# One gather per expert from an on-chip lookup, one stage for router and experts, and a new reading order of the gated delta's products

## The chip, the cores and the metric

The kernel runs on one core of a Trainium2 chip (trn2). The metric is device time in microseconds of one execution of the whole program, the median of the runs shown. TensorE (PE), VectorE (DVE), ScalarE (ACT), GpSimd (POOL) and SyncE (SP) run their own instruction lists side by side and meet at semaphores.

## What is computed

The reference is a small hybrid model on 4 sequences of 256 tokens with 256 channels, in float32. Seven residual steps follow one another: linear attention, a ternary feed-forward, softmax attention, the same feed-forward, windowed attention, a mixture of experts, a gated delta rule, and the mixture of experts again. The change touches the two mixtures and the gated delta:

```python
x = x + _L1_ffn_ref(_layernorm(x), ...)      # mixture of experts, 16 experts, 4 per token, 1024 tokens
x = x + _L1_attn_b_ref(_layernorm(x), ...)   # gated delta, 16 key heads, 32 value heads
x = x + _L1_ffn_ref(_layernorm(x), ...)      # the mixture again, the same weights

scores = softmax(x @ gate_w.T); topk_w, topk_i = top_k(scores, 4); topk_w /= topk_w.sum(-1) + 1e-20
rank = position of a pick among all picks of its expert, in order of tokens   # kept while rank < CAP = 128
gact = silu(xg @ w_gate[e]); eout = (gact * (xg @ w_up[e])) @ w_down[e] * weight
y[token] += eout                              # sum over the token's kept experts
shared = silu(x @ sw_gate) * (x @ sw_up) @ sw_down
```

Each expert takes at most 128 tokens. With 1024 x 4 picks over 16 experts some 256 ask for each, so about half of the picks are dropped. The gated delta is a recurrence over the 256 steps of a sequence for each head, which the kernel solves in chunks of 128 steps, two per sequence.

## The kernel before

The whole program is one launch. `build` runs the parts one after another; each part opens a `stage` (line 98), a block in which the engines meet only at semaphores, and ends it with a barrier of all engines. The residual stream `resid`, the normed rows `normed` and their transposes `normed_t` stay on chip. 1024 tokens are 8 tiles of 128.

**`fill_queues` (287).** In the linear attention, SyncE writes empty rows to two DRAM arrays of expert queues (`queue_rows`, 2 MB each) and zeros to four DRAM arrays of token sums.

**`mixture_of_experts` (872), first stage.** SyncE loads eight experts' weights. TensorE makes the router's logits (L330 by the helper `token_major`), VectorE does the softmax, takes the best eight of each token (L939, L942), marks the four chosen experts and adds them to `picks`; TensorE counts picks ahead of each token with two matmuls against constants (L916, L917); VectorE turns that into a row number for each pick (L962 to L973), out of range when the expert is full. ScalarE copies the normed rows four times into `sent`, and VectorE writes each row's token number and share beside it.

**Second stage.** GpSimd scatters `sent` to `queue_rows` by 32 indirect DMAs (L997). SyncE waits for all of them and loads each expert's queue back (L1014). Jobs 0 to 7 are the shared expert on the 8 tiles, jobs 8 to 23 the 16 experts. TensorE's list is a software pipeline: in step j it transposes the next expert's rows (`turn_queue`, L1032), makes gate and up of job j (`gate_and_up`, L1048), transposes the product of job j - 1 (`turn_mid`, L1057) and makes the down product of job j - 2 (`down`, L1070). The first transposes of rows stand ahead of job 7. ScalarE takes Tanh of half the gate, VectorE makes SiLU and the product of it with two operations (L1126, L1128). ScalarE scales an expert's output by the shares (L1114), and GpSimd adds it to the token sums in DRAM by an indirect DMA that accumulates (L1005). Even experts add to one array, odd ones to the other; in each array an add waits for the one before it (`sums_done`), so there are two chains of eight. Then SyncE reads both arrays back (L1022, eight reads) and VectorE adds them to `resid` (L1140, L1141).

**`gated_delta` (1235).** One loop runs over 16 heads, each with two value heads v = 0, 1. In one turn of it every engine works on `this` head h (solving), `front` head n = h + 1 (projection, convolution, grams) and `ahead` head h + 2. The order of each engine's work in a turn is written out by hand (from L1655 on for TensorE, L1845 for ScalarE, L2055 for VectorE). What the change touches: TensorE's `level5_m` (L1576, matmuls at L1544), `norm_sums` (L1466, matmuls at L1471), and the products of the solved inverse (all matmuls at L1621): `w0`, `k_state`, `out0`, `w1`, `q_state`, `out1`. VectorE's `scale_w0` (L1959) scales w0 into `z0`, which `out0` reads; ScalarE's `behind` (L1773) scales the same w0 by other factors into `z0_behind`, which `k_state` and `q_state` read. Before, `behind` waits for `z0_done` of VectorE:

```python
def scale_w0(h, v):                                  # VectorE
    dve.wait_ge(w0_ready, 2 * h + v + 1)
def behind(h, v):                                    # ScalarE
    act.wait_ge(z0_done, 2 * h + v + 1)
for v in range(2):                                   # VectorE's order in a turn
    if this:
        scale_w0(h, v)
    if front:
        accumulate_decay(n, v)
```

After that VectorE has `use_gram` (L1979, which needs both decays), `what_is_left` (L1988), four more `use_gram`, `scale_w1` (L1995, read by `out1`) and `add_state` (L2002).

## Time and profile before

| | |
|---|---|
| time, median of 3 runs | 1771.38 us (1765.42 to 1773.38) |
| the profiled execution | 1776.94 us, its span 1775.2 us |
| TensorE busy, mean granted clock | 1459.7 us (82%), 0.916 |
| VectorE busy | 1183.3 us (67%) |
| ScalarE busy | 858.2 us (48%) |
| GpSimd busy | 329.2 us (19%) |
| first mixture of experts | 378.1 to 521.5 us |
| gated delta with its gates and norm | 521.5 to 1612 us |
| second mixture of experts | 1625.2 to 1769.1 us |

A row of a timeline begins with the start in us from the start of the span and the duration in us; then engine, line, operation, what is written and read, the shapes (partitions x elements), and in brackets how long the engine stood idle before it and what ended that. "x8" is a run of eight instructions in one row. PE is matmuls, whose ends are modelled; PEld is the loading of weights, which is left out here. The granted clock is a share of TensorE's full clock: 1.00 is 2.4 GHz and 0.50 is 1.2 GHz.

### The profile page before, as it was taken

To read this page: it belongs to the slowest core of one execution; us is meant where nothing else is said; L and a number is where in the kernel's file an instruction comes from. 1 tells how busy PE (TensorE), PEld (TensorE's weight loads), DVE (VectorE), ACT (ScalarE), POOL (GpSimd) and SP (SyncE) were. 2 spreads that over 40 slices of the span, in tenths; PEclk is the share of its full clock that TensorE was granted. 3 is DMA by queue.
4 is the path that set the end of the run, shared out by engine and by line. 5 is a ranking of instruction groups with operands and counts; after the bars stand their busy time and mean duration, and the time that the engine had idled before them with its cause. 6 is when DMAs were issued, how large, how long until landed. Compare 5 with 4: busy or idle time off the path is not lost. (4 is left out here: it accounts for less than half of the span.)

```text
span 1775.2 us, 34801 instructions
## 1 busy us (share of the span) xinstructions
PE 1459.7 (82%) x13384; PEld 1070.7 (60%) x13384; DVE 1183.3 (67%) x2885; ACT 858.2 (48%) x2495; POOL 329.2 (19%) x212
## 2 busy tenths in 40 slices
PE   6679778856934799999999999999999999955683
PEld 6544443444722476776777677677767767754473
DVE  4559648852235777886887888788888778834322
ACT  1136326521311475674676567566656756642131
POOL 1126426606230101101100110110111011010623
PEclk9799989968866899998999999999999999986887
DMA  8100000031641122212202211220221122013155
GB/s 298 66 1 1 1 0 1 1 98 49 164 77 54 26 54 61 49 25 61 54 20 63 65 18 56 61 55 19 62 65 18 56 61 54 7 20 95 51 147 118
DMA packets 172303, 99.97 MB, mean 56 GB/s; under 512 B 112505, under 2 KB 164262, under 8 KB 169835
## 3 DMA queue, kind: packets, MB, share of 16 engines
q1 hardware_dynamic: 164459, 89.31, 18.3%
q0 software_dynamic: 7680, 8.44, 2.8%
q8 instruction: 107, 1.75, 0.4%
q14 instruction: 57, 0.47, 0.1%
HBM read 72.85 MB, written 29.07 MB: 57 GB/s over the span
## 5 line engine op out<-in xcount | busy, mean ns | idle before, releaser
L1927 DVE SCALAR_TENSOR_TENSOR gd_fm<-banks,gd_taps,gd_fm 128x1020 f32<-128x1020 f32 (+2 forms) x192 | 244.2, 1273 | 34.0 <-ACT gd_fm L1732 29.4
L1461 PE MATMUL banks<-normed_t,weights 128*128 128x512 f32 x512 | 241.6, 611 | 15.3 <-PEq L110 8.1
L1913 POOL TENSOR_TENSOR gd_att_t<-gd_gram_q,gd_decay 128x1024 f32<-128x1024 f32 x32 | 75.0, 2367 | 922.9 <-DVE gd_sol L2046 922.9
L1461 PEld LDWEIGHTS banks<-normed_t,weights 128*128 128x128 f32 x512 | 95.5, 194 | 114.1 <-issue 100.3
L330 PE MATMUL banks<-weights,normed_t 128*128 128x256 f32 (+2 forms) x704 | 154.4, 378 | 5.3 <-PEq L110 5.3
L330 PEld LDWEIGHTS banks<-weights,normed_t 128*128 128x128 f32 x704 | 133.8, 207 | 21.8 <-issue 6.9
L1737 ACT ACTIVATE gd_fm<-gd_fm 128x1024 f32<-128x1024 f32 x64 | 68.1, 1064 | 137.4 <-DVE gd_fm L1927 137.4
L864 ACT ACTIVATE soft_probs<-banks,soft_shift 128x128 f32<-128x128 f32 (+1 forms) x256 | 104.0, 427 | 62.6 <-DVE soft_shift L794 62.0
L1732 ACT ACTIVATE gd_fm<-banks,gd_taps 128x1024 f32<-128x1024 f32 x64 | 71.1, 1111 | 92.4 <-PE banks L1461 92.0
L1532 PE MATMUL banks<-gd_w_out_head,gd_spare 128*128 128x256 f32 x512 | 113.3, 379 | 2.6 <-ACT gd_spare L1836 2.6
L1532 PEld LDWEIGHTS banks<-gd_w_out_head,gd_spare 128*128 128x128 f32 x512 | 97.1, 190 | 22.3 <-issue 9.9
L1126 DVE SCALAR_TENSOR_TENSOR moe_tanh<-moe_tanh,banks 128x176 f32<-128x176 f32 (+1 forms) x48 | 19.2, 399 | 131.5 <-ACT moe_tanh L1098 131.5
L666 POOL TENSOR_TENSOR soft_probs<-soft_probs,soft_recip 128x1024 f32<-128x1024 f32 x48 | 90.9, 1894 | 79.5 <-DVE soft_recip L809 43.8
L997 POOL DMA_INDIRECT queue_rows<-moe_sent,moe_to_row x64 | 62.5, 976 | 166.0 <-POOLq L110 93.1
L221 PE MATMUL banks<-consts,normed 128*128 128x128 f32 x128 | 29.0, 419 | 75.3 <-DVE normed L212 75.3
L1621 PE MATMUL banks<-gd_z_behind,gd_cross 128*128 128x128 f32 x512 | 66.6, 278 | 19.5 <-ACT gd_z_behind L1776 19.5
L1621 PEld LDWEIGHTS banks<-gd_z_behind,gd_cross 128*128 128x128 f32 x512 | 62.1, 192 | 29.8 <-ACT gd_z_behind L1776 26.1
L1815 ACT ACTIVATE gd_spare<-gd_core 128x128 f32<-128x128 f32 x256 | 75.2, 296 | 7.6 <-DVE gd_core L2002 7.6
L1499 PE MATMUL banks<-gd_fm 128*128 128x512 f32 x128 | 70.1, 632 | 3.7 <-DVE gd_a_t L1979 3.7
L221 PEld LDWEIGHTS banks<-consts,normed 128*128 128x128 f32 x128 | 25.8, 222 | 78.4 <-DVE normed L212 67.1
L1967 DVE TENSOR_TENSOR_SCAN gd_decay<-gd_decay,rows 128x1024 f32<-128x1024 f32 x32 | 72.9, 2280 | 0.0
L237 ACT ACTIVATE normed_t<-banks 128x512 f32<-128x512 f32 x24 | 13.0, 594 | 122.4 <-PE banks L221 122.4
(274 smaller groups left out, 3353.1 us busy)
## 6 DMA issues: line engine op xcount, KB each, us to landing
gd_decay<-decay_rows SPq DMA_DIRECT2D x16, 1024.0 KB, 5.0
moe_w_gu<-in_expert_gu SPq DMA_DIRECT2D x32, 352.0 KB
weights<-in_qkvz SPq DMA_DIRECT2D x16, 512.0 KB, 3.8
moe_w_down<-in_expert_down SPq DMA_DIRECT2D x32, 176.0 KB
token_sums<-consts SPq DMA_DIRECT2D x4, 1152.0 KB, 12.3
queue_rows<-consts SPq DMA_DIRECT2D x2, 2064.0 KB, 12.6
moe_queue<-queue_rows SPq DMA_DIRECT2D x32, 129.0 KB, 2.2
moe_summed<-token_sums SPq DMA_DIRECT2D x16, 256.0 KB, 4.5
```

What stands on the lines that cost most here:

```text
L330: ins = pe.matmul(out, act_t[:, k, tile * P:(tile + 1) * P], w[:, k, :], start=(k == 0), stop=(k == halves - 1))
L666: pool.tensor_tensor(mine, mine, spread(recip[:, u % DEPTH, 0:nh], [P, nh, 1024 // nh]), ALU.mult).then_inc(normalised, 1)
L864: ins = act.activation(probs[:, u % DEPTH, h * w:(h + 1) * w], flat[:, h * w:(h + 1) * w], ACT.Exp, scale=0.25, bias=shift[:, u % DEPTH, h ...
L1461: ins = pe.matmul(ps[:, 4 + 2 * (b % 2) + n, :], w_qkv[:, kk, b * P:(b + 1) * P], c.normed_t[:, kk, n * 512:(n + 1) * 512], start=(kk == 0 ...
L1499: ins = pe.matmul(ps[:, bank, :], fm[:, K, 2 * s * P:(2 * s + 1) * P], fm[:, 0:2, s * SEQ_LEN:(s + 1) * SEQ_LEN], start=True, stop=True)
L1532: ins = pe.matmul(ps[:, t // 2, (t % 2) * DM:(t % 2 + 1) * DM], spare[:, v, t * P:(t + 1) * P], wo[:, v, :], start=(v == 0), stop=(v == 1))
L1621: ins = pe.matmul(four(bank)[:, s, :], left_of(s), right_of(s), start=True, stop=True)
L1732: act.activation(fm[:, b, :].rearrange("p (s n) -> p s n", n=SEQ_LEN), by_seq(4 + 2 * (b % 2)), ACT.Copy, scale=taps[:, h, b, TAPS - 1:TAP ...
L1815: act.activation(spare[:, v, t * P:(t + 1) * P], core[:, v, t, :], ACT.Square, accum_out=sumsq[:, v, t:t + 1]).then_inc(core_squared, 1)
L1913: pool.tensor_tensor(att[:, v, :, :], gram_q[:, :, :], decay[:, v, :, :], ALU.mult).then_inc(att_ready, 1)
L1927: ins = dve.scalar_tensor_tensor(out=to[:, :, back:], in0=by_seq(4 + 2 * (b % 2))[:, :, 0:SEQ_LEN - back], scalar=taps[:, h, b, TAPS - 1 - ...
L1967: dve.tensor_tensor_scan(steps, steps, starts[:, :], 0.0, ALU.mult, ALU.add).then_inc(decay_ready, 1)
```

## The change

In the mixture of experts, router and experts share one stage. The normed rows go to DRAM once (`normed_rows`, 1024 rows and one row of zeros). For each expert VectorE compares the place of every pick with the numbers 0 to 127 and so makes a one-hot matrix in bf16 (`mark`); TensorE multiplies it by the tokens' numbers (in two bf16 parts) and shares (in three), eight matmuls of 5 columns for one expert (`look_up`, four experts at a time); VectorE sums the parts into token numbers and shares (`know_slots`). GpSimd gathers each expert's rows straight from `normed_rows` by one indirect DMA. The order of the jobs is shared tiles 0 to 6, experts 0 and 1, shared tile 7, experts 2 to 15. The rows' transposes go into the other half of the bank of the down product. SiLU comes from ScalarE's own function, and VectorE makes one product. The reads of the even sums no longer wait for the odd chain.

In the gated delta ScalarE's `behind` waits for `w0_ready` and VectorE's `scale_w0` for `behind_done`; VectorE's first `accumulate_decay` goes ahead of both scalings, two `silu` of ScalarE go behind both `behind`, `out0` drops a wait, and `norm_sums` goes between the two `level5_m`.

```diff
@@ linear attention: fill_queues becomes fill_sums
+    sp.dma_start(normed_rows[TILES * P:TILES * P + 1, :], zeros[0:1, :]).then_inc(c.filled, 16)
@@ mixture_of_experts
+    order = [(False, t) for t in range(AHEAD)] + [(True, 0), (True, 1), (False, AHEAD)] + [(True, e) for e in range(2, EXPERTS)]
+            def _(sp):
+                sp.dma_start(normed_rows[0:TILES * P, :].rearrange("(t p) d -> p t d", p=P), c.normed[:, :, :]
+                             ).then_inc(rows_written, 16)
+                for e in range(DEEP):
+                    load_expert(e)
+                for e in range(DEEP, EXPERTS):
+                    sp.wait_ge(down_ready, step_of[e - DEEP] + 1)
+                    load_expert(e)
+                for b in range(2):
+                    sp.wait_ge(sums_done[b], 16 * EXPERTS // 2)
...
+            def _(pool):
+                def gather(g):
+                    pool.wait_ge(slots_known, g + 1)
+                    for e in range(g * GROUP, (g + 1) * GROUP):
+                        pool.indirect_dma_start(
+                            out=rows[:, e, :], out_offset=None, in_=normed_rows,
+                            in_offset=bass.IndirectOffsetOnAxis(ap=token[:, e:e + 1], axis=0)).then_inc(gathered[e], 16)
...
+                pool.wait_ge(c.filled, c.filled_total)
+                pool.wait_ge(rows_written, 16)
+                gather(0)
+                gather(1)
+                gather(2)
+                add_to_tokens(0)
+                gather(3)
+                for e in range(1, EXPERTS):
+                    add_to_tokens(e)
...
+                def look_up(g):
+                    pe.wait_ge(marked, (g + 1) * GROUP)
+                    if g:
+                        pe.wait_ge(slots_known, g)
+                    for i in range(GROUP):
+                        e = g * GROUP + i
+                        for t in range(TILES):
+                            ins = pe.matmul(found(g)[:, i, :], one_hot[:, e % (2 * GROUP), t, :], parts[:, t, e, :],
+                                            start=(t == 0), stop=(t == TILES - 1))
+                    ins.then_inc(looked_up, 1)
...
+                for j in range(jobs + 2):
+                    if j < jobs:
+                        gate_and_up(j)
+                    if j == 2:
+                        rank()
+                    if j in (4, 6, 8, 10):
+                        look_up(j // 2 - 2)
+                    if 1 <= j <= jobs:
+                        turn_mid(j - 1)
+                    if j >= 2:
+                        down_and_turn_rows(j - 2)
...
+                def mark(e):
+                    if e >= 2 * GROUP:
+                        dve.wait_ge(looked_up, e // GROUP - 1)
+                    wide = [P, TILES, P]
+                    dve.tensor_tensor(one_hot[:, e % (2 * GROUP), :, :], c.const("slot").unsqueeze(1).to_broadcast(wide),
+                                      spread(place[:, :, e], wide), ALU.is_equal).then_inc(marked, 1)
...
+                    if j == 0:
+                        pick()
+                    if j == 1:
+                        split_shares()
+                        place_picks()
+                    if 1 <= j <= EXPERTS // 2:
+                        mark(2 * j - 2)
+                        mark(2 * j - 1)
+                    if j in (3, 5, 7, 9):
+                        know_slots((j - 3) // 2)
@@ gated_delta
                 def out0(h, v):
                     pe.wait_ge(z0_done, 2 * h + v + 1)
-                    pe.wait_ge(behind_done, 2 * h + v + 1)
...
                     if this:
                         level5_m(h, 0)
+                    if front:
+                        norm_sums(n)
+                    if this:
                         level5_m(h, 1)
-                    if front:
-                        norm_sums(n)
...
                 def behind(h, v):
-                    act.wait_ge(z0_done, 2 * h + v + 1)
+                    act.wait_ge(w0_ready, 2 * h + v + 1)
+                    act.wait_ge(coef_ready, h + 1)
...
                 def scale_w0(h, v):
-                    dve.wait_ge(w0_ready, 2 * h + v + 1)
+                    dve.wait_ge(behind_done, 2 * h + v + 1)
...
-                    for v in range(2):
-                        if this:
-                            scale_w0(h, v)
-                        if front:
-                            accumulate_decay(n, v)
+                    if front:
+                        accumulate_decay(n, 0)
+                    if this:
+                        scale_w0(h, 0)
+                        scale_w0(h, 1)
+                    if front:
+                        accumulate_decay(n, 1)
```

## Rows read from the trace of the kernel before

**Rows 1.** Timeline of TensorE (start, duration, engine, line) in the first mixture of experts.

```profile
394.20 0.80 PE L916 MATMUL banks<-moe_picks,consts 128*128 128x128 f32 x2 [9.08 <-DVE moe_picks L957]
...
403.18 6.38 PE L1048 MATMUL banks<-weights,normed_t 128*128 128x352 f32 x16 [7.75 <-PEq L110]
...
414.37 2.53 PE L1048 MATMUL banks<-weights,normed_t 128*128 128x352 f32 x8
...
418.90 2.53 PE L1048 MATMUL banks<-weights,normed_t 128*128 128x352 f32 x8
...
447.99 0.69 PE L1032 MATMUL banks<-consts,moe_queue 128*128 128x128 f32 x2 [15.33 <-DMA moe_queue<-queue_rows]
...
462.60 0.39 PE L1032 MATMUL banks<-consts,moe_queue 128*128 128x128 f32 x2
462.82 1.36 PE L1048 MATMUL banks<-moe_w_gu,moe_queue_t 128*128 128x176 f32 x8
...
465.10 0.39 PE L1032 MATMUL banks<-consts,moe_queue 128*128 128x128 f32 x2
```

**Rows 2.** Timeline of GpSimd, the last of the 32 scatters of the first mixture.

```profile
443.81 0.97 POOL L997 DMA_INDIRECT queue_rows<-moe_sent,moe_to_row  x1 [0.30 <-issue]
```

**Rows 3.** Timeline of GpSimd, the odd chain's first and last scatter-add, and L1005's landings.

```profile
470.45 1.57 POOL L1005 DMA_INDIRECT token_sums<-moe_expert_out,moe_queue  x1 [0.92 <-ACT moe_expert_out L1114]
...
507.10 1.55 POOL L1005 DMA_INDIRECT token_sums<-moe_expert_out,moe_queue  x1 [0.35 <-issue]
DMA to landing us min/median/max: 3.7/3.8/7.2
```

**Rows 4.** Timelines of SyncE's queue and VectorE, the read-back of the sums.

```profile
510.94 3.96 SPq L1022 DMA_DIRECT2D moe_summed<-token_sums  x8
520.79 0.69 DVE L1141 TENSOR_TENSOR resid<-moe_summed,resid 128x512 f32<-128x512 f32 x1
```

**Rows 5.** Waits of TensorE, 560 to 1612 us: us in total, times, longest.

```profile
PE banks L1621 <- ACT gd_z_behind L1776: 19.5, 16, 1.2
PE banks L1544 <- ACT gd_xy L1755: 5.6, 9, 1.0
```

**Rows 6.** Busy time by stretch: stretch, length, PE, PEld, DVE, ACT, POOL, PEclk, DMA share, GB/s.

```profile
378.00:385.10 7.10, 6.96 (x32) 6.90 (x32) 0.00 (x0) 0.00 (x0) 0.00 (x0) 0.50 0.84 230
412.00:433.00 21.00, 20.67 (x94) 15.42 (x92) 7.22 (x15) 5.15 (x10) 16.12 (x17) 1.00 0.21 71
```

**Rows 7.** Timeline of TensorE, 64 small matmuls of the gated delta.

```profile
1003.04 1.14 PE L1544 MATMUL banks<-gd_yx,gd_a_t 64*64 64x32 f32 x64
```

**Rows 8.** Timeline of VectorE: a small operation, a product, two products of 128x1024.

```profile
402.14 0.17 DVE L973 SCALAR_TENSOR_TENSOR moe_to_row<-moe_full,moe_spot 128x8 uint32<-128x8 f32 x1
413.45 0.53 DVE L1128 TENSOR_TENSOR moe_mid<-banks,moe_tanh 128x352 f32<-128x352 f32 x1
1039.66 2.48 DVE L2008 TENSOR_TENSOR gd_core<-gd_core,normed 128x1024 f32<-128x1024 f32 x2 [0.53 <-ACT gd_spare L1815]
```

**Rows 9.** Timeline of ScalarE, the table load ahead of the second mixture.

```profile
1625.17 1.28 ACT L922 ACT_TABLE_LOAD   x1 [0.60 <-PEq L110]
```

**Rows 10.** Timeline of TensorE in two heads: w0 of v = 1, out1, norm sums.

```profile
1024.22 1.05 PE L1621 MATMUL banks<-gd_v_tm,weights 128*128 128x128 f32 x8
1036.33 2.00 PE L1621 MATMUL banks<-gd_z,gd_att_t 128*128 128x128 f32 x16
1074.90 1.06 PE L1471 MATMUL banks<-gd_spare,consts 128*32 128x512 f32 x8
```

**Rows 11.** Timelines of VectorE and ScalarE in that head: both scalings, scale_w1, behind.

```profile
1023.55 0.69 DVE L1961 TENSOR_TENSOR gd_z<-banks,gd_coef 128x512 f32<-128x512 f32 x1 [2.97 <-PE banks L1621]
1026.36 0.66 DVE L1961 TENSOR_TENSOR gd_z<-banks,gd_coef 128x512 f32<-128x512 f32 x1
1035.55 1.28 DVE L1995 TENSOR_TENSOR gd_z<-banks,gd_coef_neg 128x512 f32<-128x512 f32 x2
1027.06 1.14 ACT L1776 ACTIVATE gd_z_behind<-banks,gd_coef_behind 128x128 f32<-128x128 f32 x4 [1.34 <-DVE gd_z L1961]
```

More of the change, by code:

```diff
@@ L284, in load_and_normalise, with fill_sums @@
     c.background_total = 16 * 3
[L287 to L289 removed]
+def fill_sums(sp, c, sums, normed_rows):
+    zeros = c.const("zeros")
     sp.wait_ge(c.background, c.background_total)
[L291 to L294 removed]
+    sp.dma_start(normed_rows[TILES * P:TILES * P + 1, :], zeros[0:1, :]).then_inc(c.filled, 16)
     for rows in sums:
@@ new lines, in mixture_of_experts @@
+        picks, place = sb("picks", [P, TILES, EXPERTS]), sb("place", [P, TILES, EXPERTS])
+        share, rest = sb("share", [P, TILES, EXPERTS]), sb("share_rest", [P, 2, TILES, EXPERTS])
+        parts = sb("parts", [P, TILES, EXPERTS, PARTS], BF16)
+        one_hot = sb("one_hot", [P, 2 * GROUP, TILES, P], BF16)
+        token_f, token, slot_share = sb("token_f", [P, EXPERTS]), sb("token", [P, EXPERTS], U32), sb("slot_share", [P, EXPERTS])
+        rows, rows_t = sb("rows", [P, EXPERTS, DM]), sb("rows_t", [P, 3, 2, P])
@@ L979, in mixture_of_experts @@
+        silu, mid, mid_t = sb("silu", [P, 2, SHARED]), sb("mid", [P, 2, SHARED]), sb("mid_t", [CHUNK, 2, 4, P])
         expert_out = sb("expert_out", [P, RING, DM])
-        summed = sb("summed", [P, SEQS, 2, 2, DM])
-        width = [SHARED if j < TILES else INTER for j in range(jobs)]
-        scattered, sums_done = c.software_dma.pop()
-        with stage(nc, "own_dve", "queue_turned", "queue_copied", "gu_ready", "tanh_ready", "mid_ready",
+        summed = sb("summed", [P, 2, SEQS, 2, DM])
@@ L984, in mixture_of_experts @@
+        gathered, sums_done = c.software_dma.pop()
+        with stage(nc, "own_dve", "logits_ready", "shifted", "exp_done", "picks_ready", "ranks_ready", "marked", "looked_up",
+                   "slots_known", "rows_written", "queue_copied", "gu_ready", "silu_ready", "mid_ready",
                    "mid_turned", "mid_copied", "down_ready", "down_read", "out_copied", "combined",
-                   *[f"queue_loaded{e}" for e in range(EXPERTS)], *[f"sums_back{s}" for s in range(SEQS)],
-                   *[f"w_loaded{b}" for b in range(DEEP)]) as (
@@ L1025, in _, with rank @@
+                pool.wait_ge(c.filled, c.filled_total)
[7 more added lines that the diff above has]
+                    add_to_tokens(e)
             @block.tensor
             def _(pe):
-                def turn_queue(e):
-                    pe.wait_ge(queue_loaded[e], 16)
-                    if e:
-                        pe.wait_ge(queue_copied, e)
-                    for kk in range(2):
-                        ins = pe.transpose(ps[:, 7, kk * P:(kk + 1) * P], queue[:, e, kk * P:(kk + 1) * P],
-                                           c.const("ident"))
-                    ins.then_inc(queue_turned, 1)
+                def rank():
+                    pe.wait_ge(picks_ready, 1)
+                    flat = picks[:, :, :].rearrange("p t e -> p (t e)")
+                    pe.matmul(rank_cols, c.const("excl"), flat, start=True, stop=False)
+                    for back in range(1, TILES):
+                        ins = pe.matmul(rank_cols[:, back * EXPERTS:], c.const("ones"), flat[:, 0:(TILES - back) * EXPERTS],
+                                        start=False, stop=(back == TILES - 1))
+                    ins.then_inc(ranks_ready, 1)
@@ L1080, in _ @@
                     if j >= 2:
[L1081 removed]
+                        down_and_turn_rows(j - 2)
             @block.scalar
             def _(act):
[L1085 to L1092 removed]
+                act.wait_ge(shifted, 1)
+                act.activation(logits[:, :, :], logits[:, :, :], ACT.Exp).then_inc(exp_done, 1)
+                for j in range(jobs + 2):
                     if j < jobs:
@@ new lines, in place_picks @@
+                def place_picks():
+                    dve.wait_ge(ranks_ready, 1)
+                    own(dve.scalar_tensor_tensor(out=place[:, :, :], in0=picks[:, :, :], scalar=-65536.0,
+                                                 in1=rank_cols.rearrange("p (t e) -> p t e", t=TILES),
+                                                 op0=ALU.mult, op1=ALU.add))
+                def mark(e):
[4 more added lines that the diff above has]
+                                      spread(place[:, :, e], wide), ALU.is_equal).then_inc(marked, 1)
@@ new lines, in _ @@
+                    if j == 0:
[8 more added lines that the diff above has]
+                        know_slots((j - 3) // 2)
+                for b in range(2):
+                    for s in range(SEQS):
+                        dve.wait_ge(sums_back[b * SEQS + s], 16)
+                        if not b and not s:
+                            dve.wait_ge(down_read, TILES)
+                        if b:
+                            dve.wait_ge(combined, s + 1)
+                        to = c.resid[:, 2 * s:2 * s + 2, :]
+                        dve.tensor_tensor(to, summed[:, b, s, :, :], to, ALU.add).then_inc(combined, 1)
```

330 lines of the change are left out of this document (141 added, 189 removed).

## The prediction

> **What bounds the kernel now.** I read the clock and busy shares by stretch first, then the timelines of each engine in the first mixture-of-experts stage (378 to 521.5 us; the second, 1625 to 1769 us, repeats it), then the waits and one head of the gated delta. In the expert stage TensorE stands still twice. From 385.1 to 394.2 us and again to 403.2 VectorE alone works out who goes where; TensorE's 9.08 us wait for the picks is in [rows 1]. Then GpSimd issues 32 scatters at 0.97 + 0.30 us each, the last at 443.81 [rows 2]. TensorE has seven shared tiles to fill that time and then waits 15.33 us for the first expert's rows, at 447.99 [rows 1]. After that an expert costs TensorE 2.50 us (462.60 to 465.10) and a shared tile 4.53 us (414.37 to 418.90). The end of the stage is set by GpSimd: 16 scatter-adds in two chains, each add waiting for the one before it in its chain. The odd chain goes from 470.45 to 507.10, 7 intervals of 5.24 us, and its last add lands 3.8 us later [rows 3]. Reading the sums back and adding them takes from 510.94 to 521.48 [rows 4]. In the gated delta TensorE is nearly always busy, and its one regular stall is 19.5 us in 16 waits for z_behind [rows 5].
>
> **The expert stages, step by step.** The change takes out the scatter to DRAM, its reload, the second half of the routing on VectorE and a stage border. It adds a 1 MB write of the normed rows (early on SyncE's queue, ahead of the weights; 4 MB of scatters and reloads goes), a one-hot per expert on VectorE, four look-ups of 32 bf16 matmuls on TensorE, and 16 gathers on GpSimd. What sets the end is then this path, from the first stage's 378.1 us:
>
> 1. Logits, as before, to 385.1; TensorE's granted clock is 0.50 there [rows 6], the lower of its levels (1.2 GHz). It goes on at once with the shared tiles.
> 2. TensorE up to the end of the fourth look-up. Seven shared jobs whole: 7 x 4.53 = 31.7. The first two gate-and-ups took 6.38 us where later ones take 2.53, since the clock came up only then: 1.3 more. The eighth shared job's gate-and-up: 2.5. Two experts whole and the third's row transposes and gate-and-up, 2 x 2.50 + 0.22 + 1.36, with 0.2 for one more pair of transposes: 6.8 [rows 1]. Ranks: 8 matmuls at 0.11 (two transposes in 462.60 to 462.82): 0.9.
> 3. The look-ups, four of 32 pairs of weight load and matmul, bf16, 5 columns. No row shows them. Above: 0.11 us for a 128x128 pair in fp32 [rows 1], 3.5 a look-up. Below: 64 pairs of 64x64 in 1.14 us [rows 7], 0.6 a look-up. The weights have the transposes' shape, so I take 2.5 near that end: 10.0 in all.
>
> The sum of 2 and 3 is 53.2, so the last look-up ends at 438.3. The Trainium skill (TensorE: Matmul & The Clock Gate, Back-to-back issue gap) gives about 81 ns for a sustained pair at 128 columns, by which a look-up would be an estimated 2.6 us and the stage 0.4 us longer. No run here shows it yet.
>
> 4. Three small VectorE operations (0.17 each and their gaps, 0.65 [rows 8]), then GpSimd: 0.92 to start [rows 3], the last four gathers at 1.27, 0.3: the second add can start at 445.2. It stands behind those gathers in GpSimd's queue; this is the new wait, and the odd chain hangs on it.
> 5. Seven intervals at 5.24: 481.9. The last add lands at 485.7. TensorE is done before, near 475 (438.3, the eighth shared job's rest 2.0, 13 experts' rest at 2.5 and a drain of 2), so the chain decides, not TensorE.
> 6. Read-back: the even sums are read and added while the odd chain ends, so half of 10.5 remains and one add: 6.0. End 491.7 against 521.5: 29.8 less. Twice: 59.6.
>
> Costed at nothing, with the cover. (a) VectorE's routing: picks needed 9.1 us after the logits before (394.2), and TensorE reaches the ranks after two gate-and-ups, a turn and a third gate-and-up, 385.1 + 6.38 + 4 x 0.11 + 2.53 = 394.5; a wait of under 1 us is left. (b) Sixteen one-hots: 128x1024 at 1.24 [rows 8], two per job. With one product of 0.53 and a residual add of at most that, VectorE needs 3.5 of the 4.53 us of a shared job; at over 1.7 us each they would lead. (c) The first gathers: TensorE needs expert 0's rows a job and a turn and a down product after the look-up, 4.53 + 2.0 = 6.5 us; VectorE, GpSimd's start and one gather take 0.65 + 0.92 + 0.97 and a landing. Scatter landing and reload together took 4.2 (443.81 to 447.99), so the landing is less: covered. (d) SiLU in place of Tanh and two products: one VectorE operation of the size of a product (0.53 [rows 8]) fewer a job, off TensorE's path. It adds activation-table loads: Exp to SiLU in both stages, SiLU to Exp before the gates. A load is 1.28 us [rows 9] and stands beside TensorE's first gate-and-up or the gates' projections; uncovered, 3 x 1.28 = 3.8. The Trainium skill (ScalarE: Activation LUTs, What ACT_TABLE_LOAD costs) speaks against the change here: each switch is said to cost about 2.66 us, the load and a drain; uncovered that would be an estimated 8 us. The trace shows the 1.28, not the drain. (e) Filling DRAM early loses 4 MB of queue rows in a stage that doesn't wait for it: 0. Constants grow by 134 columns, 69 KB: under 0.3 us at the start if at all.
>
> **The gated delta.** Now: the first products w0 of the second value head end at 1025.27 [rows 10]; VectorE scales head 0 (1023.55), scans a decay, scales head 1 (1026.36), and only then ScalarE makes z_behind (1027.06, 1.14 us) and TensorE goes on [rows 11]. After: ScalarE reads w0 first, 1025.3 to 1026.45, and TensorE's 1.2 us wait is gone. But VectorE scales head 1 behind that, at 1026.5 instead of 1026.36. The decay scan moved ahead fills VectorE's idle time before 1023.55, yet the second scan, 16 uses of the grams, the left products and the second scaling still follow head 1's scaling without a gap (1026.36 to 1035.55 and on), and out1 needs the first of them: TensorE started out1 at 1036.33, some 0.1 us after it was ready. So the wait moves from z_behind to out1 and returns 0.1 later: -0.1 us a head. What is left is the norm sums (1.06 us, [rows 10]) put between the two level-5 products, where TensorE waited for ScalarE's copies: 5.6 us in 9 waits, the others booked as issue gaps of like length [rows 5]; some 0.6 a head. The conv taps that they need end before the first of the two products does, in the heads that I read. Net 0.5 x 16 = 8 us, between a loss of 2 (only the 0.1) and the full 19.5 + 10 = 29.
>
> **Sum.** 59.6 + 8 = 67.6 us. The profiled execution takes 1776.9 (span 1775.2), 0.3% over the median of the runs, 1771.4; the saving is taken off the median: **1704 us**.
>
> **Rivals.** *The chains don't hold back the gated delta*: VectorE regains slack that I don't see, and the whole 29 us come: 1683. For it: the wait is regular, 16 times 1.2. Against: out1's start at VectorE's heels. *The expert stage is more crowded than summed*: gathers, weights and scatter-adds share the DMA engines, so an interval is 6 instead of 5.24 (landings went to 7.2 [rows 3]), 5 us a stage; look-ups at 3.5 us, 4 a stage; in all 1722. *Slower than before*: TensorE's clock isn't granted. It stayed at 0.50 through 7 us of logits in which TensorE was busy 6.96 [rows 6], and rose only in dense 352-column work; the look-ups are narrower than the logits and stand among the shared tiles, the very work that raised it. At half clock the 86 us of TensorE work after the logits (51.9 to the last look-up, 2.0 and 32.5 behind it) become 172; the stage would end near 385.1 + 172 + 12 = 569, 48 us later than now instead of 30 earlier, and the kernel would take about 1771 + 95 - 8 = 1858. It decides from the point at which TensorE's end moves from 475 to past the chain's by 30 us, so with some 40 of the 86 us at the lower level. Against: each look-up has 2 us or more of dense matmuls on both sides, and the clock stood at 1.00 through all of 412 to 433 with ScalarE and VectorE waits between [rows 6]. *The change doesn't remove the serial part*: VectorE holds TensorE up job by job; with one-hots at 2.5 us a job is 6 us, 8 x 1.5 = 12 us a stage: 1728.
>
> **Chances.** Forecast 0.62; full gain in the gated delta 0.12; crowded or VectorE-bound expert stages 0.21; lower clock 0.05. The range takes the look-ups at 0.6 us and intervals of 4.4 (landing 3.8 and issue) below, -13 a stage, and the crowded case with no gain in the gated delta above: 1677 to 1733. A measurement of this kernel can tell about 0.5% from no change; nearly every case but the lower clock is far beyond that: faster 0.94, same 0.02, slower 0.04.
>
> **What would show it.** Right: TensorE busy without a long gap from the logits to the last expert; a look-up's 32 matmuls in about 2.5 us; first add near 436, second behind four gathers near 445; stage end near 492, 114 us after its start; no wait for z_behind, a new wait of TensorE for VectorE's second scaling ahead of out1, and a head of 62.3 us instead of 62.8. Wrong: a granted clock near 0.5 in the shared tiles, TensorE waiting for the marks or for the gathered rows, GpSimd's adds spaced by more than 6 us, or a head shorter by over 1.5 us.

## The result and the profile after

The changed kernel takes **1693.89 us** (median of four runs, 1686.41 to 1696.29) against 1769.93 for the kernel before on the same chip: a ratio of 0.9563, 95% interval 0.9534 to 0.9591. Forecast were 1704 in a range of 1677 to 1733. Its profiled execution took 1694.53 us (span 1692.6) against 1776.94 (1775.2), so the two traces differ by 82.6 us where the medians differ by 76.

The four stretches of the traces add up to that difference. A stretch of a mixture goes from the first logits matmul to the next norm's first matmul, in the second mixture to the end of the span. The gated delta lies between them.

| stretch, us | before | after | difference | forecast |
|---|---|---|---|---|
| up to the first logits | 378.1 | 380.3 | +2.1 | 0 |
| first mixture | 150.6 | 114.6 | -36.0 | -29.8 |
| gated delta, from its norm to the next logits | 1096.5 | 1085.9 | -10.6 | -8 |
| second mixture | 150.0 | 111.9 | -38.1 | -29.8 |

The first row is not the change's: in the twelve further kernels below, with this same front, the first logits start between 375.3 and 381.0.

TensorE's timeline of the first mixture after the change (start, duration, engine, line) answers [rows 1]:

```profile
380.26 6.98 PE L324 MATMUL banks<-weights,normed_t 128*128 128x16 f32 x32 [1.76 <-PEq L107]
387.07 6.98 PE L997 MATMUL banks<-weights,normed_t 128*128 128x352 f32 x16
...
396.69 0.38 PE L968 MATMUL banks<-moe_picks,consts 128*128 128x128 f32 x2
396.92 1.63 PE L970 MATMUL banks<-moe_picks,consts 128*128 128x112 f32 x14
398.40 0.62 PE L1006 MATMUL banks<-consts,moe_mid 128*88 128x128 f32 x4
...
407.49 0.95 PE L981 MATMUL banks<-moe_parts,moe_one_hot 128*128 128x5 bf16 x32
408.30 0.62 PE L1006 MATMUL banks<-consts,moe_mid 128*88 128x128 f32 x4
...
433.24 0.95 PE L981 MATMUL banks<-moe_parts,moe_one_hot 128*128 128x5 bf16 x32
434.04 0.62 PE L1006 MATMUL banks<-consts,moe_mid 128*88 128x128 f32 x4
...
468.73 1.90 PE L1025 MATMUL banks<-moe_w_down,moe_mid_t 88*128 88x256 f32 x8
...
494.85 3.68 PE L218 MATMUL banks<-consts,normed 128*128 128x128 f32 x16 [24.22 <-DVE normed L209]
```

The bracketed waits for picks and for the first expert's rows are gone; from 387 to 470 TensorE has no gap, and its granted clock is 1.00 from 394 to 459 (stretches below). A look-up of 32 matmuls is followed 0.81 us after its start (407.49 to 408.30), not 2.5.

GpSimd's timeline, answering [rows 2, 3]: the first add (expert 0, of the even chain), the first of the last four gathers, then adds of the odd chain (experts 1, 3, 7, 9 and 15). Below it are the read-back on SyncE's queue and, by VectorE's timeline, the last adds to `resid`, answering [rows 4]:

```profile
433.75 1.62 POOL L949 DMA_INDIRECT token_sums<-moe_expert_out,moe_token  x1 [0.30 <-issue]
435.68 0.99 POOL L941 DMA_INDIRECT moe_rows<-normed_rows,moe_token  x1 [0.30 <-issue]
...
440.73 1.62 POOL L949 DMA_INDIRECT token_sums<-moe_expert_out,moe_token  x1 [0.30 <-issue]
...
446.59 1.57 POOL L949 DMA_INDIRECT token_sums<-moe_expert_out,moe_token  x1 [2.34 <-DMA token_sums<-moe_expert_out,moe_token]
...
459.13 1.56 POOL L949 DMA_INDIRECT token_sums<-moe_expert_out,moe_token  x1 [1.05 <-DMA token_sums<-moe_expert_out,moe_token]
...
463.54 1.56 POOL L949 DMA_INDIRECT token_sums<-moe_expert_out,moe_token  x1 [0.88 <-DMA token_sums<-moe_expert_out,moe_token]
...
476.60 1.56 POOL L949 DMA_INDIRECT token_sums<-moe_expert_out,moe_token  x1 [0.83 <-DMA token_sums<-moe_expert_out,moe_token]
```

```profile
478.00 4.52 SPq L933 DMA_DIRECT2D moe_summed<-token_sums  x8
```

```profile
483.60 4.08 DVE L1179 TENSOR_TENSOR resid<-moe_summed,resid 128x512 f32<-128x512 f32 x6 [0.20 <-DMA moe_summed<-token_sums]
```

The odd chain takes 35.87 us for seven intervals: 18.4 for the three up to 459.13, which stand beside the weights' loading, and 17.5 for the four behind it. The stretches by time show that (columns as in [rows 6]; DMA share and GB/s come last), and an add lands 5.4 us after its issue in the first of these two stretches and 3.7 in the second (medians):

```profile
380.00:387.20 7.20, 6.94 (x33) 6.97 (x33) 0.69 (x2) 0.00 (x0) 0.00 (x0) 0.50 0.85 258
394.00:459.00 65.00, 65.00 (x476) 55.73 (x475) 35.10 (x68) 23.15 (x60) 28.59 (x23) 1.00 0.47 133
440.70:459.10 18.40, 18.40 (x120) 17.00 (x118) 2.72 (x8) 9.67 (x29) 9.44 (x6) 1.00 0.87 222
459.10:476.60 17.50, 11.53 (x71) 10.18 (x69) 1.36 (x4) 6.79 (x19) 12.46 (x8) 0.90 0.48 60
```

In the gated delta, TensorE's waits (us in total, times, longest) answer [rows 5]:

```profile
PE banks L1659 <- DVE gd_z L2033: 10.8, 15, 0.7
PE banks L1537 <- DVE gd_a_t L2017: 10.2, 16, 3.5
PE banks L1582 <- ACT gd_xy L1792: 0.6, 1, 0.6
PE banks L1659 <- ACT gd_z_behind L1814: 0.3, 1, 0.3
```

The 19.5 us for z_behind are gone. In their place stand 10.8 ahead of out1 and some 6.7 in 15 waits of 0.44 ahead of the fifth gram (`gram(n, 4)`, which waits for the first `use_gram`; the expectations below call it the third). The single 3.5 is in the prologue and was there before too.

### The profile page after: what moved, and what is told of

It reads as the page before. It is cut to its first block and busy times, and to the rows that moved or that the text cites. A ratio compares the mean times of both kernels' runs of the same rounds, so it can differ in the third digit from the quotient of the medians.

```text
span 1692.6 us, 35143 instructions
## 1 busy us (share of the span) xinstructions
PE 1460.1 (86%) x13664; PEld 1076.5 (64%) x13664; DVE 1192.4 (70%) x2825; ACT 848.6 (50%) x2490; POOL 302.5 (18%) x180
## 5 line engine op out<-in xcount | busy, mean ns | idle before, releaser
L1499 PEld LDWEIGHTS banks<-normed_t,weights 128*128 128x128 f32 x512 | 94.7, 192 | 109.9 <-issue 96.3
L1659 PE MATMUL banks<-gd_z,gd_att_t 128*128 128x128 f32 x512 | 63.9, 278 | 10.8 <-DVE gd_z L2033 10.8
L734 PEld LDWEIGHTS banks<-consts,soft_probs 128*128 128x128 f32 x384 | 41.8, 142 | 48.3 <-issue 44.5
L2017 DVE SCALAR_TENSOR_TENSOR gd_a_t<-banks,gd_coef_neg,gd_decay 128x128 f32<-128x128 f32 x256 | 68.9, 342 | 1.8
L785 DVE TENSOR_REDUCE soft_top<-banks 128x4 f32<-128x1024 f32 (+1 forms) x48 | 58.6, 1221 | 15.5 <-PE banks L723 11.4
```

Of the source, the lines that this page charges most:

```text
L1499: ins = pe.matmul(ps[:, 4 + 2 * (b % 2) + n, :], w_qkv[:, kk, b * P:(b + 1) * P], c.normed_t[:, kk, n * 512:(n + 1) * 512], start=(kk == 0 ...
L2017: ins = dve.scalar_tensor_tensor(out=a_t[:, t, v, :], in0=bank[:, at:at + P], scalar=coef_neg[:, h % 2, t, v:v + 1], in1=decay[:, v, t, :] ...
```

## The experiments

The 95% intervals of these medians reach some 0.3% to either side, about 5 us. Where an edit is worth less than about twice that, I go by stretches of the trace. For the gated delta that is the time of one head: the start of ScalarE's scaling of v (gd_v_tm) in the second and in the fifteenth head, over 13. Two rows show how it is read, of the changed kernel: (1429.97 - 627.58) / 13 = 61.72.

```profile
627.58 4.19 ACT L1861 ACTIVATE gd_v_tm<-banks,gd_k_norm 128x128 f32<-128x128 f32 x16
...
1429.97 4.19 ACT L1861 ACTIVATE gd_v_tm<-banks,gd_k_norm 128x128 f32<-128x128 f32 x16
```

### The gated delta in parts

**moe_only**: the function `gated_delta` of the kernel before, all else as changed.

```diff
@@ gated_delta, every edit of the change undone
                 def behind(h, v):
-                    act.wait_ge(w0_ready, 2 * h + v + 1)
-                    act.wait_ge(coef_ready, h + 1)
+                    act.wait_ge(z0_done, 2 * h + v + 1)
...
```

> The changed kernel with the gated delta of the kernel before: only the expert stages are changed. From the two traces, the stretch from the end of the first expert stage to the second one's logits is 10.6 us shorter after the change (1085.9 against 1096.5), so this kernel should take 1693.9 + 10.6 = about 1704.5 us, and the rest of the gain (some 66 us against the kernel before) is the expert stages'. Rival: the 10.6 us are a difference between two executions (the profiled one of before lies 0.4% over its median) and not the edits'; then it takes 1694.

**reorder_only**: the norm sums go back.

```diff
                         level5_m(h, 0)
-                    if front:
-                        norm_sums(n)
-                    if this:
                         level5_m(h, 1)
+                    if front:
+                        norm_sums(n)
```

> The changed kernel with the norm sums put back behind both level-5 products; ScalarE still reads w0 first. Theory: the reading order alone moves a wait. In the traces TensorE's 19.5 us for z_behind go, and 10.8 us ahead of out1 and 6.7 us ahead of the third gram come, so it gains some 2 us of 10.6; the level-5 waits for ScalarE (5.6 us and like gaps) come back. Expected: 1693.9 + 8.5 = about 1702 us. Rival: the reading order carries the gain and the norm sums only swap places: 1694 to 1696.

**norms_only**: the reverse; waits, scans and SiLU as before, and only the norm sums moved. (Of the two `silu` behind both `behind`, the second stood there before the change too.)

```diff
@@ gated_delta of the kernel before
                         level5_m(h, 0)
-                        level5_m(h, 1)
                     if front:
                         norm_sums(n)
                     if this:
+                        level5_m(h, 1)
                         level5_xy(h, 0)
```

> The changed kernel with the gated delta of before except that the norm sums stand between the two level-5 products: VectorE scales w0 first and ScalarE reads z0, as before. Theory: this move carries most of the gated delta's gain, 0.5 us a head; expected 1693.9 + 2 = about 1696 us, with TensorE's 19 us for z_behind back in the trace and no wait for z. Rival: the order of the readers carries the gain: 1702 to 1704.

| kernel | median us | a head, us | norm to logits, us |
|---|---|---|---|
| before | 1769.9 | 62.70 | 1096.5 |
| moe_only | 1704.7 | 62.41 | 1094.7 |
| reorder_only | 1704.6 | 62.32 | 1098.5 |
| norms_only | 1701.7 | 61.73 | 1088.3 |
| changed | 1693.9 | 61.72 | 1085.9 |

The head of 62.70 holds one of 67.9; without it the kernel before has 62.27. That of moe_only holds one of 64.9; without it moe_only has 62.20. TensorE's waits, the first two rows of norms_only, the others of reorder_only:

```profile
PE banks L1659 <- ACT gd_z_behind L1814: 18.7, 16, 1.2
PE banks L1537 <- DVE gd_a_t L2017: 4.9, 1, 4.9
```
```profile
PE banks L1537 <- DVE gd_a_t L2017: 11.6, 16, 4.9
PE banks L1659 <- DVE gd_z L2033: 10.8, 15, 0.7
PE banks L1582 <- ACT gd_xy L1792: 6.7, 12, 1.0
```

The reading order of w0, the edit that names this part of the change, gives nothing that these traces can tell: 0.1 us a head, or a loss of 0.1 without moe_only's long head, and no gain in the whole stretch (1098.5 against 1094.7). It turns one wait of 1.2 into two that make 1.16. Moving the norm sums gives 0.5 to 0.7 a head, takes the waits for gd_xy at L1582 down to 0.6 us and leaves the 18.7 us for z_behind where they were. The heads and waits bear out the theory. The medians alone don't: those of reorder_only and norms_only lie too close to tell them apart (0.9598 to 0.9646 and 0.9566 to 0.9635 of before), and the 1701.7 of norms_only is nearer to its rival (1702 to 1704) than to the 1696 expected. The expert stages alone are worth 67 us (1771.9 to 1704.7), the gated delta 11 by the medians. Six further kernels with the changed gated delta have 1088 to 1093 us in that stretch, 2 to 8 less than the two with the old one, so 10.6 is at the high end.

**scans_first**: the second decay scan ahead too.

```diff
                     if front:
                         accumulate_decay(n, 0)
+                        accumulate_decay(n, 1)
                     if this:
                         scale_w0(h, 0)
                         scale_w0(h, 1)
-                    if front:
-                        accumulate_decay(n, 1)
```

> The changed kernel with VectorE's second decay scan (2.28 us) also ahead of the two scalings of w0, where VectorE stands idle 1.68 and 1.07 us for ScalarE's reading. Theory: the waits that came in place of z_behind's, 0.72 us for z and 0.44 us for the third gram in a head, are VectorE running late by less than these 2.28 us; the scan is off its path, both waits go, and 15 heads give 1.15 x 15 = 17 us: about 1677 us. Rival: another wait takes their place (the first scaling comes 0.6 us later, and out0 or the third gram waits for a copy by ScalarE): 1690 to 1694.

Measured: 1675.88 us, 18 less by the medians; a head takes 60.08 instead of 61.72 in the traces. VectorE's rows of one head of the changed kernel show what the edit fills, and TensorE's waits of scans_first show both new waits gone (3.7 is the prologue's):

```profile
981.53 0.69 DVE L1999 TENSOR_TENSOR gd_z<-banks,gd_coef 128x512 f32<-128x512 f32 x1 [1.68 <-ACT gd_z_behind L1814]
983.29 0.69 DVE L1999 TENSOR_TENSOR gd_z<-banks,gd_coef 128x512 f32<-128x512 f32 x1 [1.07 <-ACT gd_z_behind L1814]
983.90 2.28 DVE L2005 TENSOR_TENSOR_SCAN gd_decay<-gd_decay,rows 128x1024 f32<-128x1024 f32 x1
```
```profile
PE banks L1537 <- DVE gd_a_t L2017: 3.7, 1, 3.7
```

The waits were VectorE's lateness. Of the 1.64 us a head the two waits are 1.16. The matmuls right behind a wait also took 0.1 longer each time (2.05 against 1.95 at out1). The last 0.3 stays open. The stretch from the norm to the logits is 1059.9 us long, 26 less than in the changed kernel; the two mixtures of this trace are 1.9 and 1.6 us longer. Whether the scan would bring as much with the old reading order, no run here shows.

### What sets the end of the expert stage

**add1_early**:

```diff
                 add_to_tokens(0)
+                add_to_tokens(1)
                 gather(3)
-                for e in range(1, EXPERTS):
+                for e in range(2, EXPERTS):
```

> The changed kernel with the second add put ahead of the last four gathers in GpSimd's queue. Theory (step 4 of the prediction): the odd chain hangs on these gathers; its first add starts when expert 1's output is there, at 436.9 instead of 440.73, so each stage ends 3.8 us earlier and the kernel takes 1693.9 - 7.6 = about 1686 us. Rival: the adds of 440 to 459 are paced by the weight loads beside them (odd intervals of 5.9 to 6.3 us until 459.13, of 4.4 after), so an earlier first add only waits longer for the next: 1692 to 1694.

Measured: 1694.90 us, no change. The add did come early, 56.6 us after the logits' start instead of 60.5, but the last one at 97.0 instead of 96.3. The gain is lost at the chain's next link: the add of expert 3 starts at 65.5 instead of 66.3. It couldn't gain more than 1.7, since in the changed kernel that expert's output is copied at 444.90 and its add starts at 446.59; and the four gathers, moved behind the second add, now stand ahead of the adds of experts 2 and 3. So the edit moves the gathers by one link of the chain; what the chain would be without them it doesn't show. The intervals from there to the last add make 31.5 us, 30.0 in the changed kernel.

**deep16**:

```diff
-    DEEP, RING, GROUP, PARTS = 8, 4, 4, 5
+    DEEP, RING, GROUP, PARTS = 16, 4, 4, 5
-        summed = sb("summed", [P, 2, SEQS, 2, DM])
+        summed = rows[:, :, :].rearrange("p (b s t) d -> p b s t d", b=2, s=SEQS)
```

> The changed kernel with buffers for all 16 experts' weights instead of 8, so that all weights are loaded ahead of the gathers and none beside the adds; the sums are read back into the buffer of the gathered rows to make room. Theory: the first three odd intervals (5.86, 6.28, 6.26 us) are long for the weight loads beside them and become 4.37 like the later four; the last add starts at 471.4 instead of 476.6, where TensorE's last output (470.3) binds as well: 5 us a stage, about 1684 us. Rival: the early intervals are long for another reason (pace of the experts, the gathers' landing), and nothing changes: 1692 to 1695.

Measured: 1695.87 us, no change. GpSimd's timeline of deep16 (adds of experts 3, 11, 13 and 15) and a stretch of it:

```profile
443.99 1.57 POOL L949 DMA_INDIRECT token_sums<-moe_expert_out,moe_token  x1 [1.03 <-ACT moe_expert_out L1083]
...
463.88 1.56 POOL L949 DMA_INDIRECT token_sums<-moe_expert_out,moe_token  x1 [0.94 <-ACT moe_expert_out L1083]
...
468.44 1.56 POOL L949 DMA_INDIRECT token_sums<-moe_expert_out,moe_token  x1 [0.99 <-ACT moe_expert_out L1083]
...
472.94 1.56 POOL L949 DMA_INDIRECT token_sums<-moe_expert_out,moe_token  x1 [1.01 <-DMA token_sums<-moe_expert_out,moe_token]
```

```profile
439.40:457.80 18.40, 18.40 (x119) 17.00 (x118) 2.74 (x8) 9.68 (x29) 12.43 (x8) 1.00 0.47 58
```

The mechanism is right: with the weights gone (DMA share 0.47 instead of 0.87) an add lands after 3.8 us instead of 5.4 (medians of these stretches), the intervals of 5.9 to 6.3 us are gone, and 18.4 us hold eight adds instead of six. The gain isn't there, since the adds now wait for ScalarE's copies of TensorE's outputs, one each 2.5 us. Only the last two intervals (463.88 to 472.94) are the chain's own. The last add comes 94.9 us after the logits' start, 1.4 earlier than before the edit (0.5 in the second mixture).

**deep16_add1**: both edits.

> Both together: all weights loaded ahead, and the second add ahead of the last four gathers. Theory: TensorE now sets the end, its last output being there at 470.3, so the last add can start at about 470.6 against 476.6: 6 us a stage, about 1682 us; the two gains (3.8 and 5) don't add up. Rival: the chains still set the end and the gains add: 8.8 a stage, 1676 us; or neither does anything: 1693.

Measured: 1693.96 us; the last add at 94.9 us again, where 90 was expected: "TensorE's last output" was the wrong end. Behind expert 11 two intervals of the chain follow, since TensorE ends its last experts faster than the chain takes them.

**best** is deep16_add1 with the edit of scans_first, so all three edits shown above:

```diff
                     if front:
                         accumulate_decay(n, 0)
+                        accumulate_decay(n, 1)
...
-                    if front:
-                        accumulate_decay(n, 1)
```

> All three together: weights for all experts loaded ahead, the second add ahead of the last four gathers, and VectorE's second decay scan ahead of the scalings of w0. The stages lie apart, so the gains should add: 1693.9 - 12 - 17 = about 1665 us. Rival: the scan brings nothing (another wait in its place): 1682.

**shared_last** goes on from best:

```diff
-    order = [(False, t) for t in range(AHEAD)] + [(True, 0), (True, 1), (False, AHEAD)] + [(True, e) for e in range(2, EXPERTS)]
+    order = [(False, t) for t in range(AHEAD)] + [(True, e) for e in range(EXPERTS)] + [(False, AHEAD)]
```

> The last kernel with all three edits (1669.9 us), with the eighth shared tile moved from behind expert 1 to behind expert 15. Theory: with the weights loaded ahead the adds follow TensorE's outputs at 2.5 us each up to expert 11, so TensorE sets the end; 4.5 us of its work moved behind the experts brings the last outputs 4.5 us earlier. The third add still stands behind the last four gathers (66.5 us after the logits start), and six intervals of 4.4 from there give 92.9 against 95 now: 2 to 3 us a stage, about 1665 us. Rival: the chains set the end already, nothing changes: 1670.

Measured: best 1669.88 us, shared_last 1668.90 us, 0.9415 (0.9392 to 0.9438) of the kernel before and the fastest of all here. Of best's gain over the changed kernel, 24 us, the scan alone has 18; the other 6 are within what medians can tell, and no 12 are added. In shared_last the last adds come where the theory put them, 92.3 us after the first logits (92.9 expected; best has 95.7), and 91.8 in the second mixture (best has 92.9); the stage is 111.2 us long against 114.7, the second 109.2 against 110.3. The medians show 1 us of these 4.6, so by them the rival, no change, isn't excluded. The two traces can't settle it by their length, since the gated delta, the same code in both, takes 1062.3 us in best and 1072.3 in shared_last. What sets the end is seen from how far an add of the first mixture starts behind the copy of its output. In best that is 0.3 to 0.5 us from expert 5 to expert 13, so TensorE's order paces the adds and the chain adds its last interval. In shared_last it is 2.3 to 5.0 from expert 2 to expert 13: with the outputs earlier, the last four gathers and then the odd chain's own intervals (26.8 us for six from the add of expert 3) set the end.

**read_late**:

```diff
                 for b in range(2):
                     sp.wait_ge(sums_done[b], 16 * EXPERTS // 2)
+                for b in range(2):
                     for s in range(SEQS):
```

> The changed kernel with the even sums' read-back held until the odd chain has ended as well, as in the kernel before. Theory (step 6 of the prediction): the even sums' read and add lie beside the odd chain's last add, so the tail grows from 6.7 us to the 10.5 of the kernel before, 3.8 us a stage: about 1701 us. Rival: the odd sums' read is what ends last in any case: 1694 to 1696.

Measured: 1701.61 us, 7.7 more where 7.6 were expected; the first mixture is 2.5 us longer and the second 7.1. That the median agrees so well is luck. From the last add's start to the last sum it takes 13.4 us in the first mixture (11.1 in the changed kernel) and 13.5 in the second (11.4), so the read order is worth 2.1 to 2.3 a stage, not 3.8. The rest of the second mixture's 7.1 stands ahead of the read-back: its last add starts 5.0 us later after the logits (99.6 instead of 94.6), and nothing in the edit explains that.

### The covers: look-ups, clock and VectorE

**lookups_x4**:

```diff
                         e = g * GROUP + i
-                        for t in range(TILES):
-                            ins = pe.matmul(...)
+                        for again in range(4):
+                            for t in range(TILES):
+                                ins = pe.matmul(...)
```

> The changed kernel with every look-up's 32 matmuls issued four times over (each time from the start, so the sums are the same). Theory: TensorE is without a gap up to the last expert and sets the pace of the adds, so the added 3 x 0.81 = 2.4 us a look-up, 9.7 us a stage, come back whole: 1693.9 + 19.5 = about 1713 us, with 3.3 us for one look-up in the trace. Rival (my prediction's 2.5 us a look-up was right and the row shows only part of it): 3 x 2.5 x 4 = 30 a stage, 1754. Rival: the look-ups lie beside other work: under 5 us.

Measured: 1726.55 us, 32.7 more where 19.5 were expected. A look-up of 128 matmuls takes 3.25 us from its start to the next instruction, four times 0.81, so the price of the row was whole: 25 ns for each pair. Nearly all of the rest is TensorE's clock, by the estimate below. The stretches of look-up 1 and what follows it, then of look-up 2, then behind look-ups 3 and 4, then behind look-up 1 of the second mixture, and two rows of TensorE:

```profile
402.20:405.50 3.30, 3.30 (x130) 3.26 (x128) 0.56 (x1) 0.47 (x1) 0.00 (x0) 1.00 0.02 5
405.50:414.80 9.30, 9.30 (x48) 6.97 (x46) 6.33 (x11) 2.01 (x4) 4.70 (x4) 1.00 0.19 56
414.80:418.10 3.30, 3.30 (x130) 3.30 (x129) 0.51 (x1) 0.46 (x1) 0.00 (x0) 0.90 0.02 5
418.10:424.70 6.60, 6.60 (x27) 5.70 (x24) 2.66 (x7) 0.98 (x2) 3.77 (x4) 0.53 0.24 68
...
431.30:439.10 7.80, 7.80 (x26) 5.47 (x23) 3.45 (x7) 0.76 (x2) 3.78 (x4) 0.58 0.24 68
...
444.80:449.20 4.40, 4.40 (x26) 3.86 (x24) 0.76 (x4) 1.34 (x3) 2.74 (x3) 0.62 0.28 63
...
1625.00:1632.90 7.90, 7.90 (x26) 5.34 (x22) 3.63 (x7) 0.59 (x1) 4.92 (x4) 0.57 0.17 50
```
```profile
405.94 1.89 PE L1026 MATMUL banks<-shared_down,moe_mid_t 88*128 88x256 f32 x8
...
418.90 3.62 PE L1026 MATMUL banks<-shared_down,moe_mid_t 88*128 88x256 f32 x8
```

Behind three of the four look-ups of the first mixture the granted clock stands at 0.53 to 0.62, so most of the stretch at the lower level (1.2 GHz), and the same eight matmuls take 3.62 us instead of 1.89. At full clock these 18.8 us would be an estimated 6.6 x 0.53 + 7.8 x 0.58 + 4.4 x 0.62 = 10.8, so 8.0 are lost; with the 9.7 of look-ups that makes 17.7, and the stage is 18.2 longer (132.8 against 114.6). In the second mixture the clock falls behind the first look-up alone (0.57 for 7.9 us) and is 1.00 behind the other three: an estimated 3.4 lost, 13.1 with the look-ups, and the stage is 13.2 longer (125.1 against 111.9).

**marks_x2**: each one-hot is written twice (the same `tensor_tensor`, awaited, ahead of the one that counts).

> The changed kernel with every expert's one-hot written twice by VectorE. Theory (cover b of the prediction): VectorE has 0.5 product, 0.4 residual add, 2.35 for two one-hots and some 0.3 for the slots in a shared job of 4.6 us, and 2.4 more make it about 6 us, the pace of the stage in the eight jobs with one-hots: 8 x 1.4 = 11 us a stage, about 1716 us, with TensorE waiting for the marks or for the product. Rival: VectorE's work isn't ahead of TensorE's by job, and only the look-ups wait, 4 to 5 us a stage: 1703.

Measured: 1722.96 us, 29 more where 22 were expected. TensorE's waits in the first mixture, and by its timeline the gate-and-up behind the last of them:

```profile
PE banks L981 <- DVE moe_one_hot L1139: 3.6, 3, 2.4
PE banks L1006 <- DVE moe_mid L1156: 3.2, 3, 1.7
PE banks L1030 <- DMA moe_rows<-normed_rows,moe_token: 1.9, 1, 1.9
```

```profile
421.24 4.02 PE L997 MATMUL banks<-weights,normed_t 128*128 128x352 f32 x8
```

VectorE now leads: TensorE waits 8.7 us for it and for the rows, and behind these waits the clock falls as well (0.66 from 421 to 426; 2.53 us of products take 4.02). The stage is 13.6 us longer, and the second 11.7, where 11 were expected; this trace's gated delta is 6.6 us longer too, which the edit doesn't touch.

## Why the prediction was right, point by point

The forecast is 10 us above the median and its range holds it. In the first mixture the steps make up the whole miss of 6.2 us (36.0 less against 29.8): measured minus forecast is -0.2 for the logits, +0.5 for the rest of TensorE's work ahead of the last look-up's end, -6.8 for the look-ups, -0.2 for step 4, -0.8 for the intervals and +1.3 for the read-back.

- **Steps 1 and 2, TensorE ahead of the look-ups: right within 0.5 us, by two errors that offset each other.** The logits took 6.98 us at a clock of 0.50. The first two gate-and-ups took 6.98 instead of 6.38, and the ranks 1.7 (396.69 to 398.40) instead of 0.9: each of the eight float32 matmuls is two instructions in the rows (2 and 14), and I counted eight. Against these 1.4 us, I counted the second expert's down product (0.87) ahead of the last look-up, and it stands behind it (434.50 to 435.36).
- **Step 3, the look-up, is the term that was mis-sized:** 0.81 us each, 3.2 in all, where 10.0 stood. The bounds, 0.6 to 3.5, held it; I chose the upper end because the weights have the transposes' shape, but bf16 pairs of 5 columns run at 25 ns, near the 64 small matmuls of [rows 7]. The Trainium skill (TensorE: Matmul & The Clock Gate, Back-to-back issue gap) has 81 ns for a sustained pair at 128 columns, and it was my use of it that carried that to 5 columns; its table there has an issue floor of about 25 ns for 1 to 64 columns, for a matmul without its weight load, and the 25 ns of these pairs agree with that. These 6.8 us are more than the whole miss of 6.2 in the first mixture and most of the 8.3 in the second (38.1 against 29.8).
- **Step 4: right.** 6.7 us from the end of the last look-up (434.04) to the second add (440.73), 6.9 forecast. That the last add hangs on this one wait isn't shown: add1_early takes the second add out of it, and the chain's next add gains 0.8.
- **Step 5: the sum right, the interval a mean of two kinds.** Seven intervals took 35.87 us, 36.7 forecast. They aren't alike: 6.1 beside the weights' loads, 4.37 after. They weren't in the kernel before either (6.2 for the three up to 489.19, 4.5 for the four after), so 5.24 was the mean of two kinds. "The chain decides, not TensorE" holds in the changed kernel, where each add of the odd chain starts 1.7 to 4.5 us after its output is copied. But the margin is small: without the loads the adds go at TensorE's 2.5 an expert, 5.0 a pair, so that taking the weight loads away from the chain ends the adds only 0.5 to 1.4 us earlier (deep16). The rival of 6 us an interval was true for three of seven.
- **Step 6: right in size.** From the last add to the last sum took 11.1 us (476.60 to 487.68); 3.8 and 6.0 were forecast. By read_late the read order saves 2.1 to 2.3 us a stage, where 4.5 (10.5 to 6.0) was forecast.
- **Covers.** (a) no wait for the ranks; (b) one-hots 2.35 for two, as summed, and marks_x2 shows what it costs if they lead; (c) no wait for gathered rows; (d) six table loads instead of three, and the SiLU load is covered, as ScalarE's rows show: behind it ScalarE still waits 2.11 us for TensorE. The drain that the prediction sets against the change isn't seen: behind the loads that end at 501.54 and 542.24 the next activation starts 0.01 us later.

```profile
388.32 1.28 ACT L1059 ACT_TABLE_LOAD   x1
391.72 0.46 ACT L1059 ACTIVATE moe_silu<-banks 128x352 f32<-128x352 f32 x1 [2.11 <-PE banks L997]
```

- **The gated delta: right, mechanism and size.** The wait moved from z_behind to out1, and the norm sums carry the gain: 0.1 (or -0.1) and 0.5 to 0.7 a head by reorder_only and norms_only, where -0.1 and 0.6 were forecast. What the prediction didn't have is that the fifth gram would share the wait (0.44 a head). The rival of the full 29 us didn't come by this change, but VectorE's slack was there: scans_first has it, 28.8 us below moe_only by the medians.
- **The slower rival, the clock,** didn't come, with 1.00 in every stretch from 394 to 459. But its mechanism is real: lookups_x4 has it, with look-ups four times as long, behind four of eight.

## What to carry to other kernels

Where a wait moves rather than goes, look at the engine that was late in the first place: a 2.28 us scan moved ahead of VectorE's two reads, into its own idle time, was worth 18 us, and the reading order by itself nothing. When a serial chain and an engine's pace both come to some 5 us a pair, shortening one alone gives little (deep16); moving work of the engine behind the last link ended the adds 3.4 and 1.1 us earlier in the traces (shared_last), which the medians don't yet show. Price a new small operation by the rows nearest in columns and type, and give the chosen end a reason of its own.

## What the runs showed of the hardware that was not expected

- Look-ups of 32 bf16 pairs (128x128 weights, 5 columns) at 25 ns a pair: 0.81 us for 32 and 3.25 for 128.
- TensorE was busy 3.30 of 3.30 us in those 128 pairs, and yet the granted clock fell right behind three of four of them in the first mixture and one of four in the second, to 0.53 to 0.62 over 4.4 to 7.9 us of dense float32 products. Behind the 0.81 us of 32 such pairs it stayed at 1.00 in both mixtures of the changed kernel.
- A scatter-add's interval in its chain was 5.9 to 6.3 us beside weight loads (DMA share 0.87, landing after 5.4 us in the median) and 4.37 without them (0.48, 3.7). One interval of 5.8 stands in deep16_add1 too, between the adds of experts 5 and 7, without loads beside it.
